# Gated cross-attention and FFN: five calls of VectorE's order moved, and the context transposes moved on TensorE

## The edit

On VectorE, `folded` moves from ahead of `normalise(1)` to behind it, `context_rows` from between the last two products to the end of the step behind `key_sums`, and `reciprocals` from behind `layernorm_apply` to ahead of it. On TensorE the context transposes move from ahead of `spread_reciprocals(3)` to behind the last query logits, ahead of `k_transposed(2)`. The work is the same. The diff has the same moves for step 1 (`combine and not residual`) and the later steps; here the later steps:

```diff
 # TensorE
                 spread_reciprocals(2)
                 q_logits(2)
                 less_max(2)
-                ctx_transposed()
                 spread_reciprocals(3)
                 q_logits(3)
                 less_max(3)
+                ctx_transposed()
                 k_transposed(2)
...
 # VectorE
                     k_maxima(0)
                     q_maxima(1)
                     k_maxima(1)
+                    reciprocals()
                     if not last:
                         layernorm_apply(p + 1)
-                    reciprocals()
                     q_maxima(2)
                     k_maxima(2)
...
                 normalise(0)
                 bound_norms(r2)
+                normalise(1)
                 folded()
-                normalise(1)
                 normalise(2)
-                context_rows()
                 if last:
                     less_zero(p, *weights, 0)
                 normalise(3)
                 key_sums()
+                context_rows()
```

## What the kernel has to compute

```python
qh = softmax(Wq @ layernorm(x), axis=-2) * SCALE     # per head, over 64 channels
kh = softmax(Wk @ ctx, axis=-1)                      # over the 512 positions
context = einsum('bhdn,bhen->bhde', kh, vh)
out = einsum('bhde,bhdn->bhen', context, qh)         # then Wo, + bo
x = x + tanh(g_xattn) * out / norm(out) * g * sqrt(DIM)
x = x + tanh(g_ffn) * ffn(layernorm(x))              # 4-bit weights, 512 -> 1376 -> 512
```

## Baseline

| what | value |
|---|---|
| time, median of 3 | 686.31 us (685.57 to 686.65) |
| profiled execution: time, span | 685.41 us, 683.6 us |
| TensorE (PE) busy | 655.9 us, 96% of the span |
| VectorE (DVE) busy | 588.5 us, 86% |
| ScalarE (ACT) busy | 467.9 us, 68% |
| GpSimd (POOL) busy | 382.2 us, 56% |
| TensorE's share of the chain that ended last | 77% (VectorE 9%, ScalarE 4%) |
| one `normalise` product on VectorE | 1216 ns, 64 of them |
| load of one pair's context, from issue to landing | 2.8 us |
| third `normalise` of two neighbouring steps, start | 263.57 and 287.42 us |
| TensorE's granted clock from 118 to 406 us | 1.00 |

### Its profile

The page is one execution under the profiler, slowest core; times in us unless marked ns, Lnnn a source line. Parts: engine busy times, 40 slices in busy tenths (PEclk is TensorE's granted clock), DMA queues, the critical chain, the costliest instruction groups (busy, mean ns, idle before and its releaser), DMA issues.

```text
span 683.6 us, 14565 instructions
## 1 busy us (share of the span) xinstructions
PE 655.9 (96%) x5141; PEld 343.6 (50%) x5141; DVE 588.5 (86%) x785; ACT 467.9 (68%) x822; POOL 382.2 (56%) x448
## 2 busy tenths in 40 slices
PE   7899999999999999999999988999999999999995
PEld 6454555455455545545554533445444544454443
DVE  7677889989898988888888578999999999988987
ACT  4787677667767767776776746667766765666663
POOL 6212433433442443334246297798788877887886
PEclk8999999999999999999999999999999999999999
DMA  4112312412322221122111100000010001000102
GB/s 116 36 38 69 94 40 69 102 44 63 93 76 54 68 83 33 57 76 75 40 52 26 26 6 2 1 1 2 0 40 23 1 1 47 17 1 16 47 0 63
DMA packets 32047, 28.98 MB, mean 42 GB/s; under 512 B 20047, under 2 KB 22234, under 8 KB 32002
## 3 DMA queue, kind: packets, MB, share of 16 engines
q1 hardware_dynamic: 29594, 27.73, 14.7%
q10 hardware_dynamic: 2408, 0.70, 0.4%
HBM read 22.42 MB, written 4.23 MB: 39 GB/s over the span
## 4 chain that ended last, share of the span: by engine, by line
PE 77%; DVE 9%; ACT 4%; issue 4%; POOL 3%; DMA 2%; SPq 1%; DVEq 0%; POOLq 0%
PE pair L1418 8%; PE small_pair L1124 7%; PE pair L1419 7%; PE pair L1205 6%; PE small_pair L1093 6%; PE pair L1079 5%; PE pair L1442 4%; PE pair L1454 4%; PE small_pair L1418 4%; PE small_pair L1108 4%; PE small_pair L1419 4%; PE pair L1058 3%; ACT eq L721 3%; PE pair L1237 2%; DVE eq L1685 2%
## 5 line engine op out<-in xcount | busy, mean ns | idle before, releaser
L1815 DVE SCALAR_TENSOR_TENSOR acc<-pair,scale_T,acc 128x512 f32<-128x512 f32 (+1 forms) x176 | 131.7, 749 | 15.5 <-ACT acc L868 2.3
L712 ACT ACTIVATE ek<-pair,kneg 128x512 f32<-128x512 f32 x128 | 86.6, 683 | 35.0 <-DVE kneg L1680 34.9
L621 POOL TENSOR_TENSOR yT<-yT,y_scaled 128x512 f32<-128x512 f32 (+1 forms) x78 | 100.5, 1290 | 4.7 <-ACT y_scaled L893 3.9
L1685 DVE TENSOR_TENSOR eq<-eq,pair 128x1024 f32<-128x1024 f32 x64 | 77.8, 1216 | 24.0 <-PE pair L1188 24.0
L1675 DVE TENSOR_REDUCE qmax<-pair 128x16 f32<-128x1024 f32 x64 | 78.0, 1219 | 17.3 <-PE pair L1058 17.3
L1418 PE MATMUL pair<-ek,w_gu 128*128 128x512 f16 (+1 forms) x235 | 91.3, 389 | 1.5 <-DVE acc L1815 1.2
L1419 PE MATMUL pair<-ekT,w_gu 128*128 128x512 f16 (+1 forms) x235 | 89.1, 379 | 0.0
L721 ACT ACTIVATE eq<-pair 128x1024 f32<-128x1024 f32 x64 | 65.7, 1026 | 23.1 <-PE pair L1215 23.0
L1680 DVE TENSOR_REDUCE kneg<-pair 128x2 f32<-128x1024 f32 x64 | 77.8, 1216 | 3.1 <-PE pair L1079 3.0
L1442 PE MATMUL pair<-in_hi,d_int 128*128 128x512 f32 (+1 forms) x132 | 75.7, 575 | 1.3 <-DVE yT L1854 1.3
L599 POOL TENSOR_TENSOR inter<-act_gate,acc 128x512 f32<-128x512 f32 (+1 forms) x43 | 55.2, 1283 | 38.7 <-issue 15.3
(11 more groups left out here) (206 smaller groups left out, 1463.0 us busy)
## 6 DMA issues: line engine op xcount, KB each, us to landing
xall<-in_x SPq DMA_DIRECT2D x16, 256.0 KB, 2.7
ctx_raw<-in_ctx SPq DMA_DIRECT2D x16, 256.0 KB, 2.8
out_x<-xall SPq DMA_DIRECT2D x16, 256.0 KB, 2.0
zero<-zeros_plus SPq DMA_DIRECT2D x8, 344.0 KB, 3.9
packed<-in_L_ffn_gate_qweight SPq DMA_DIRECT2D x4, 688.0 KB
packed<-in_L_ffn_up_qweight SPq DMA_DIRECT2D x4, 688.0 KB
packed<-in_L_ffn_down_qweight SPq DMA_DIRECT2D x10, 256.0 KB
zero<-zeros_plus SPq DMA_DIRECT2D x5, 256.0 KB, 3.8
```

The source lines that it names most:

```text
L621: pool.tensor_tensor(yT16[:, nt, :] if it == IT - 1 else total, total, y_scaled[:, nt, :], ALU.add).then_inc(z_add, 1)
L712: act.activation(ek[:, b, t, :], k_pairs[t % 2][:, b, :], ACT.Exp, bias=kneg[:, b, t:t + 1], scale=-1.0, accum_out=ksum[:, k_slot(b, t):k_ ...
L1685: dve.tensor_tensor(e, e, dve_pair[:, :, :], ALU.mult).then_inc(q_norm, 1)
L1815: dve.scalar_tensor_tensor(out=acc[0:w, n % 2, m, :], in0=gu_bank[(8 * n + job) % 3][0:w, :], scalar=scale_T[0:w, it, 4 * m + g:4 * m + g ...
```

## Forecast, written ahead of the run

TensorE was taken to bound the attention steps, VectorE mattering where TensorE waits for it. Net 1.75 - 0.25 = 1.5 us a step over 13 steps, 19.5 us: about 705 us, range 694 to 714.

## On the chip

The edit cost 3.0% of the run time.

The changed kernel takes 706.36 us (median of 4, 706.15 to 707.46) against 686.32 us before (median of 4): a ratio of 1.0297, 95% interval 1.0279 to 1.0315. It is 20 us slower. The profiled execution took 706.38 us.

The account below looks back on a forecast made before the run.

Parts of the forecast that it names:

- The stall for the load, 1.2 us a step: VectorE's statistics: the second transfer, issued at about T+0.1 (T: first query product), lands at T+2.9, wanted at T+1.68; 1.2 us stall.
- The reciprocals, 0.95 us less 0.4 us of slack: Reciprocals before xn delay ScalarE's cast and exponentials, which release the fourth key product: 0.95 us less 0.4 us slack.
- Where TensorE loses the time: Fourth key product on TensorE: 1.2 + 0.95 - 0.4 = 1.75 us later, the rest of the step following behind it.
- The gain at the step's end, 0.25 us a step: Copy behind the fourth normalise: TensorE's 0.17 us idle before the first query product goes, and about 0.1 us more.

## Review

### Why the time rose by 20 us, and the prediction with it

The main cause is the input load. SyncE issues it behind the context transposes of the step, since the context goes to the buffer that they read. Moved to the last place but one on TensorE, they release the load 0.4 us behind the next step's first query product in place of 1.2 us ahead of it, and VectorE's layernorm statistics stand waiting for it: 19.1 us in 13 steps, 1.2 us before. With x loaded ahead of that wait, the statistics waiting for x alone and all other moves kept, the kernel took 687.56 us in place of 706.36: some 18 of the 20 us are gone, 1 us of which the early load gives the old order as well. The moves of the transposes and their copy without the others cost 14.3 us, some 1.6 of them, by the profile, from a longer stretch of TensorE's granted clock at 0.50 ahead of the attention's steps. The second cause is the reciprocals ahead of xn, 8.2 us alone.

The prediction was 705 us with a range of 694 to 714, from 1.75 us lost and 0.25 us gained in each of 13 steps. Point by point:

- **The stall for the load, 1.2 us a step.** Right in cause, somewhat small: the wait is 19.1 us over 13 steps, 1.47 us each. The prediction took the issue for 0.1 us behind the first query product; it is 0.38 us behind, and 1.43 us of waiting followed in that step. The transfer's 2.78 us from issue to landing was as before. The Trainium skill, "DMA: Bandwidth & Descriptors", section "Anatomy of one DMA", gives about 2.0 us plus the bytes over 436 GB/s for a DMA that GpSimd issues: for 256 KB, 2.6 us by estimate. The trace comes near it with 2.78 us, for a transfer that SyncE issued. By that rule half the bytes would save some 0.3 us (an estimate from the page's rate; it was not run); what the runs tried is to start the transfer sooner.
- **The reciprocals, 0.95 us less 0.4 us of slack.** Right for the late steps that the prediction read: alone the reciprocals made them 0.47 us longer. The early steps have less slack and grew by 0.74 us, and in all the reciprocals cost 8.2 us alone, and 6.7 us where the load no longer stalls. TensorE's wait at the fourth key product shows it, 8.9 us with the reciprocals alone. In a late step that product waits 0.42 us, since ScalarE's exponentials used to be ready before TensorE wanted them.
- **Where TensorE loses the time.** This step was wrong. The prediction put all of it, 1.2 + 0.95 - 0.4 = 1.75 us, at the fourth key product. The trace shows two places: 12.5 us at the output product (the matmuls for the output of pair p-2), which waits for the gated output that VectorE makes behind the statistics, and 12.0 us at the fourth key product. The prediction left out that the gated output was ready only 0.80 us before the output product started, less than the stall. The sum, 24.5 us, is still near 1.75 us times 13 (22.8 us), because both waits lie behind the same sequence of VectorE, and what is lost at the first is not lost again at the second: with the transposes and their copy late alone, the output product waits 12.4 us and the fourth key product has no such wait. The slack, too, counts once. In the four steps between 267 and 352 us of the trace before, from the denominators' product to that of the squared norms, the reciprocals alone add 0.47 us, the late transposes and copy alone 0.90, and the whole change 1.85, which is more than the two together.
- **The gain at the step's end, 0.25 us a step.** Right in kind, too large: 0.17 us. The first query product comes 0.33 us sooner (9.89 us behind the product of the squared norms in place of 10.22), and its wait for the last normalising product, 3.2 us before, is gone. But the denominators' product behind it comes only 0.17 us sooner, 10.49 us in place of 10.66. With both losses taken away (x loaded early, reciprocals back) the kernel took 680.82 us, 4.4 us under the kernel before, of which the early load gives the old order 1 us.
- **The folding.** The prediction gave it no term, and alone it measures nothing (685.46 us, ratio 1.000 within 0.1%). But the gain at the step's end needs it: with the transposes and their copy late and the folding still ahead of the second product, the denominators' product comes at 10.65 us as before. The prediction put the gain down to the copy alone.

That the rise of 20.0 us came so near the 19.5 us of the sum is in part luck. The loss is not 1.5 us in each of 13 steps: of the 13 between the first gated output and the last, 11 lose 1.83 us each and the other two hardly anything.

The two losses measured apart, 8.2 and 14.3 us, add up to 22.5 us, more than 20. Most of the excess was lost ahead of the attention's steps, with the clock at 0.50: over the same 13 steps the traces have 7.9 and 12.0 us, 19.9 together, against 20.2 for the whole change. In the whole change two effects nearly cancel that the kernels apart don't show: the slack that is used up once, 0.48 us in each of those four late steps, and the gain that needs the folding, 0.17 us in every step.

### What to carry to other kernels

Before an operation is moved to a later place, ask what it releases: here the moved transposes released a buffer, the buffer a load, and the load the first thing that a busy engine does in the next step. A load that shares a wait with another inherits its release; x had storage of its own and needed no release. A semaphore of its own and an issue ahead of the wait turned a loss of 20 us into one of 2.4, and with the reciprocals back into a gain of 4.4; the semaphore alone was not tried. On an engine that feeds the bottleneck by way of another, put first what the other waits for (xn), and last what only a later product needs (the reciprocals). And a move that measures nothing alone can count beside another: the folding's 0.17 us a step showed only once the transposes were late.

A gap that comes again in every step on the engine that should be full is the sign of it. The Trainium skill, "Perfetto Trace Analysis", section "Identifying Performance Opportunities", says that such bubbles can mean too little memory for the next tile. Here the trace agrees in part: the context's buffer was what the load waited for, and VectorE's statistics with it 13 times, but the statistics needed only x, which had a buffer.
